# First stage of a fused layer: router with the tokens as weights, first root chain alone, eight row buffers, later tables

## The chip, the cores and the metric

One core of one Trainium2 chip runs the whole program. The metric is the device time of one launch in microseconds, median of three runs. Five engines work side by side: TensorE (PE; its weight loads are shown apart as PEld), VectorE (DVE), ScalarE (ACT), GpSimd (POOL) and SyncE (SP), which here issues nearly all DMAs. They meet only through semaphores.

## What is computed

A layer norm of 4096 tokens of width 256 feeds two branches: windowed attention with 16 heads, and a mixture of 16 experts with two chosen per token and one shared expert. The attention's output is multiplied by the SiLU of the other branch and added to the input.

```python
xn = layernorm(x)                                  # (16, 256, 256)
logits = xn @ router_w.T                           # 16 experts
idx = top_k(logits + router_bias, 2)               # chosen with the bias
w = softmax(logits)[idx]; w = w / w.sum()
ffn = sum_e w_e * (silu(xn @ Wu[e]) * (xn @ Wg[e])) @ Wd[e]
ffn += (silu(xn @ Su) * (xn @ Sg)) @ Sd            # the shared expert
q, k, v = split(xn @ w_qkv.T); q, k = rope(q), rope(k)
out = x + (softmax(mask(q k^T / sqrt(128))) v @ w_o.T) * silu(ffn)
```

## The kernel before, in words

The tokens are cut into 8 groups of 512 (`NG`, `GT`), each of 4 tiles of 128 tokens (`GJ`); two groups make a turn (`TURNS` = 4). The stages follow each other: the first stage (normalise, transpose, router logits), the shared expert with the routing tables beside it, the experts' slots, and attention with the gate, which is by far the longest.

The first stage, 0 to about 45 us, works like this. SP loads all eight groups of x; the constants (`keep`: identity, cos, sin, mask) and the small weights (`small_raw`: shared expert and router) are loaded between the fourth and the fifth group. VectorE takes the statistics of a turn's eight tiles (`stats`, L846), aggregates them (L856) and computes the reciprocal root in a chain of 13 dependent steps on 8 columns (L862 to L868). Between the steps of a turn's chain it puts the eight statistics of the next turn. It then normalises the turn's first group (L879); ScalarE normalises the second (`normalise_second`, L631). There are four buffers `xn` for the rows of a group, so a group waits for the store and the transposes of the group four before it.

For each group TensorE makes eight transposes of 128 x 128 into two banks (`x_transposed`, L1229), with the rows as weights and the identity moving. ScalarE copies the banks to `xT_raw` (`x_out`, L605); there are two such buffers, so the copy also waits for the store of the group two before it. The router (L1236) holds 16 columns of router weights still and moves the 512 tokens of `xT_raw`; that gives logits as 16 x 512, which ScalarE copies to `lgT` (`logits_out`, L621) and TensorE transposes back in four pieces (`logits`, L1245) into bank 3, tokens on partitions. The order on TensorE is written out by hand: transposes of group g + 1, router of g, logits of g - 1. SP stores the rows `xn` (L366) and the transposed groups (L370) as they get ready.

The shared stage starts when the first group's high and low halves are there (`x_hi`, L617; `x_lo`, L909; they come from the last two groups, which are still in `xT_raw`) and TensorE has left the first stage. Meanwhile VectorE starts a long dependent chain of routing (L936 and following) as soon as all logits are in bank 3. SP reloads the other groups (L380) and loads the expert weights `we` (L390) and the attention weights `qkv_raw` (L394) between the steps of this stage; the reloads wait for TensorE's progress. The expert stage needs the routing table, all stored rows and `we`. Its product L1368 also loads a 128 x 128 f32 tile for each piece of output, with 128 columns moving; it is named because it is a row of comparison. In f32 each product shows as two records, each with a weight load of its own.

Of the kernel before, what the change touches and what calls it, by code (L numbers as in the profile page):

```python
# [26 lines left out]
ALU = mybir.AluOpType  # L27
# [125 lines left out]
def build(nc, x, consts_keep, consts_route, small, we, wqkv, wv, wo, out):  # L153
# [8 lines left out]
    with ctx:  # L162
# [21 lines left out]
        with ExitStack() as low:  # L184
            sb(low, "we", [P, WE])
            sb(low, "slot_i", [P, ST], I32)
            sb(low, "eid_i", [P, ST], I32)
            sb(low, "qkv_raw", [P, QKV])
        with ExitStack() as low:
# [16 lines left out]
        with ExitStack() as a:  # L206
# [82 lines left out]
        for n in (  # L289
            "pool_carrier dve_carrier sp_carrier act_carrier "  # L290

            "keep_in route_in small_in small_hi small_lo we_in qkv_in x_in0 x_in1 x_in2 x_in3 a_stat a_aggr a_rstd a_norm0 a_norm1 "
            "a_xT a_raw a_rt a_rtev a_lg xn_out0 xn_out1 xn_out2 xn_out3 xT_out0 xT_out1 "

# [11 lines left out]
        a_norm = [s["a_norm0"], s["a_norm1"]]  # L306
        xn_out = [s[f"xn_out{i}"] for i in range(4)]
        xT_out = [s["xT_out0"], s["xT_out1"]]
# [35 lines left out]

        ROUTER_BANKS = (2, 5)


# [6 lines left out]
        def _(sp):  # L354

            for g in range(NG):
                if g == NG // 2:
                    sp.dma_start(m["keep"][:, :], consts_keep).then_inc(s["keep_in"], 16)
                    sp.dma_start(m["small_raw"][:, :], small).then_inc(s["small_in"], 16)
                sp.dma_start(m["xg"][:, g * GJ:(g + 1) * GJ, :], group_rows(x, g)).then_inc(x_in[g // 2], 16)  # L360
            sp.dma_start(m["route"][:, :], consts_route).then_inc(s["route_in"], 16)

            def store_xn(it, k):
                g = it * 4 + k
                sp.wait_ge(a_norm[k % 2], it * 2 + k // 2 + 1)
                sp.dma_start(group_rows(xn_rows, g), m["xn"][k][:, :, :]).then_inc(xn_out[k], 16)  # L366

            def store_xT(g, par):
                sp.wait_ge(s["a_raw"], g + 1)
                sp.dma_start(xT_groups[bass.ds(g, 1)].squeeze(0), m["xT_raw"][par][:, :, :]).then_inc(xT_out[par], 16)  # L370
# [131 lines left out]
        def _(pool):  # L502
# [21 lines left out]
            pool.wait_ge(s["b_tab"], 1)  # L524
            for k in range(4):
                pool.wait_ge(xn_out[k], 16 * NG // 4)
            half = CU // 2
# [25 lines left out]

            nc.gpsimd.memset(m["pT"][2][:, :, :, :], 0.0).then_inc(s["d_zero"], 1)

            def rope(r, par):
# [39 lines left out]
        def _(act):  # L596
# [22 lines left out]
            def logits_out(g):  # L619
                act.wait_ge(s["a_rt"], g + 1)  # L620
                nc.scalar.copy(m["lgT"][:, g % 2, :], bank[ROUTER_BANKS[g % 2]][0:E, :]).then_inc(s["a_rtev"], 1)  # L621

            def normalise_second(turn):

                g = 2 * turn + 1
                act.wait_ge(s["a_rstd"], RSTD_STEPS * (turn + 1))
                wait(act, xn_out[g % 4], 16 * (g // 4))
                wait(act, s["a_xT"], g - 3)
                for j in range(GJ):
                    c = turn % 2 * PAIR + GJ + j  # L630
                    last = nc.scalar.activation(m["xn"][g % 4][:, j, :], m["xg"][:, g * GJ + j, :], ACT.Identity,  # L631
                                                bias=m["shift"][:, c:c + 1], scale=m["rstd"][:, c:c + 1])
                last.then_inc(a_norm[1], 1)
# [6 lines left out]
            x_out(TURNS - 1, 0)  # L640
            logits_out(NG - 3)
            x_out(TURNS - 1, 1)
            act.wait_ge(s["a_raw"], NG)
            for i in range(2):
                logits_out(NG - 2 + i)
                x_hi(i, i)
# [190 lines left out]
        def _(dve):  # L837
# [3 lines left out]
            def stats(turn, j):  # L841

                if j == 0:
                    dve.wait_ge(x_in[turn], 32)
                    wait(dve, s["a_aggr"], turn - 1)
                ins = nc.vector.bn_stats(m["stats"][:, turn % 2 * PAIR + j, :], m["xg"][:, turn * PAIR + j, :])  # L846
                if j == PAIR - 1:
                    ins.then_inc(s["a_stat"], 1)

            def norm_turn(turn):  # L850
# [19 lines left out]
                for k, op in enumerate(ops):  # L870
                    op().then_inc(s["a_rstd"], 1)
                    if turn + 1 < TURNS and k < PAIR:
                        stats(turn + 1, k)
                    dve.wait_ge(s["a_rstd"], turn * RSTD_STEPS + k + 1)
                g = 2 * turn
                wait(dve, xn_out[g % 4], 16 * (g // 4))
                wait(dve, s["a_xT"], g - 3)
                for j in range(GJ):
                    last = ts(m["xn"][g % 4][:, j, :], m["xg"][:, g * GJ + j, :], mean[:, j:j + 1], y[:, j:j + 1], ALU.subtract, ALU.mult)  # L879
                last.then_inc(a_norm[0], 1)  # L880
# [47 lines left out]
            dve.wait_ge(s["b_const"], 5)  # L928
            dve.wait_ge(s["a_lg"], NG)
            for k in range(4):  # L930
                dve.wait_ge(xn_out[k], 16 * NG // 4)
            logits = bank[3][:, :].rearrange("p (t e) -> p t e", e=E)
# [150 lines left out]
            def weights_lo(n):  # L1083
                hi, lo = v_out_part(n)
                dve.wait_ge(s["w_hi"], QKV_PIECES + n + 1)
                tt(lo, m["d_stage"][V_OUT_STAGE[n]][:, :], hi.bitcast(F32), ALU.subtract).then_inc(s["w_lo"], 1)  # L1086

            nc.vector.memset(m["nmax"][1][:, :], 0.0).then_inc(s["out_st"], 16)
            mask = m["keep"][:, KEEP["mask"][0]:KEEP["mask"][1]]
# [122 lines left out]
        def _(pe):  # L1212
# [11 lines left out]
            def x_transposed(g):  # L1224
                k = g % 4
                pe.wait_ge(a_norm[g % 2], g // 2 + 1)
                for c in range(DC):
                    for j in range(GJ):
                        last = nc.tensor.transpose(bank[6 * (k % 2) + c][:, j * P:(j + 1) * P], m["xn"][k][:, j, c * P:(c + 1) * P], m["ident"])  # L1229
# [21 lines left out]
            pe.wait_ge(s["keep_in"], 16)  # L1251
            pe.wait_ge(s["small_in"], 16)
# [322 lines left out]
```

## Time and profile before

| what | us |
|---|---|
| median of 3 runs | 1279.61 (1279.32 to 1279.95) |
| the profiled execution | 1280.7, of which the span is 1278.6 |
| PE busy | 1235.6 (97% of the span) |
| DVE busy | 977.5 (76%) |
| ACT busy | 1029.3 (81%) |
| POOL busy | 859.8 (67%) |
| first stage, until the shared expert's first product | 45.37 |

Busy shares are averages over stages with different limits; what the change is worth is read from the first stage. PEclk is the granted TensorE clock as a share of 2.4 GHz, so 0.50 is 1.2 GHz. In this trace the first record of the granted clock comes at about 21.7 us; ahead of it the column is filled with 1.00. A PE record's duration holds a fixed tail behind the streaming of the columns, so the pace of a series is read from the starts: its whole length, less one duration, over the number of steps.

### The profile page before, as it was taken

To read this page: it belongs to the slowest core of one execution; us is meant where nothing else is said; L and a number is where in the kernel's file an instruction comes from. 1 tells how busy PE (TensorE), PEld (TensorE's weight loads), DVE (VectorE), ACT (ScalarE), POOL (GpSimd) and SP (SyncE) were. 2 spreads that over 40 slices of the span, in tenths; PEclk is the share of its full clock that TensorE was granted. 3 is DMA by queue.
4 is the path that set the end of the run, shared out by engine and by line. 5 is a ranking of instruction groups with operands and counts; after the bars stand their busy time and mean duration, and the time that the engine had idled before them with its cause. 6 is when DMAs were issued, how large, how long until landed. Compare 5 with 4: busy or idle time off the path is not lost. (4 is left out here: it accounts for less than half of the span.)

```text
span 1278.6 us, 26787 instructions
## 1 busy us (share of the span) xinstructions
PE 1235.6 (97%) x7445; PEld 1094.3 (86%) x7445; DVE 977.5 (76%) x3604; ACT 1029.3 (81%) x2863; POOL 859.8 (67%) x722
## 2 busy tenths in 40 slices
PE   4999999989999999999999999999999999999996
PEld 2578899968888888988889888889888898889885
DVE  7795455558888778877887888788878887888785
ACT  4656676689888888888888888888888888888884
POOL 0356666466876786678667866786678668766861
PEclk9999999999999999999999999999999999999999
DMA  8865655632211120112011202110211021101201
GB/s 301 306 209 182 195 168 172 148 105 64 57 23 48 35 60 14 48 40 57 15 49 39 56 15 64 41 38 15 64 49 32 15 64 52 27 14 48 64 15 42
DMA packets 119783, 97.48 MB, mean 76 GB/s; under 512 B 74208, under 2 KB 109152, under 8 KB 118880
## 3 DMA queue, kind: packets, MB, share of 16 engines
q1 hardware_dynamic: 112736, 76.99, 19.7%
q0 software_dynamic: 6912, 18.88, 6.1%
q8 instruction: 62, 1.02, 0.3%
q14 instruction: 73, 0.60, 0.2%
HBM read 55.00 MB, written 27.26 MB: 64 GB/s over the span
## 5 line engine op out<-in xcount | busy, mean ns | idle before, releaser
L561 POOL TENSOR_TENSOR rot<-rot,keep 128x512 f32<-128x512 f32 x256 | 333.4, 1302 | 232.6 <-ACT rot L752 230.3
L1218 PE MATMUL bank<-xb,wqkv_hi 128*128 128x512 f32 x1024 | 343.2, 416 | 0.0
L1104 DVE CUSTOM_DVE_ANT_0 p<-bank,keep 128x128 f32<-128x128 f32 (+1 forms) x512 | 145.6, 322 | 161.8 <-PE bank L1402 161.7
L1218 PE MATMUL bank<-wo_hi,ao 128*128 128x256 f32 x1024 | 256.7, 314 | 2.2 <-DVE ao L1182 2.1
L1126 DVE STREAM_TRANSPOSE pT<-p 32x64 f32<-32x64 f32 x1016 | 237.7, 234 | 19.4 <-ACT p L768 6.2
L761 ACT ACTIVATE p<-p,nmax 128x128 f32<-128x128 f32 (+1 forms) x512 | 213.1, 418 | 5.1 <-DVE nmax L1104 4.4
L751 ACT COPY rot<-bank 64x512 f32<-64x512 f32 x256 | 149.2, 583 | 83.9 <-PE bank L1218 80.0
L1218 PE MATMUL bank<-xb,wqkv_lo 128*128 128x512 f32 x512 | 203.2, 397 | 0.0
L768 ACT ACTIVATE p<-p,rsum 128x128 f32<-128x128 f32 (+1 forms) x512 | 191.5, 421 | 7.1 <-DVE wo_lo L1086 1.2
L1096 DVE TENSOR_TENSOR qcos<-bank,keep 128x512 f32<-128x512 f32 x256 | 175.7, 686 | 10.2 <-ACT rot L752 6.0
L1218 PEld LDWEIGHTS bank<-wo_hi,ao 128*128 128x128 f32 x1024 | 175.8, 189 | 4.6 <-DVE ao L1182 3.4
L566 POOL TENSOR_TENSOR q<-qcos,rot 128x512 f32<-128x512 f32 x128 | 166.0, 1297 | 18.8 <-POOL rot L561 0.5
L566 POOL TENSOR_TENSOR k<-qcos,rot 128x512 f32<-128x512 f32 x128 | 165.0, 1289 | 19.5 <-DVE qcos L1096 1.8
L1218 PEld LDWEIGHTS bank<-xb,wqkv_hi 128*128 128x128 f32 x1024 | 157.8, 191 | 1.0
L1218 PE MATMUL bank<-wv_hi,xb 128*128 128x512 f32 x384 | 151.6, 395 | 0.9 <-ACT v L756 0.9
L752 ACT COPY rot<-bank 64x512 f32<-64x512 f32 x256 | 147.9, 578 | 3.1
L1218 PE MATMUL bank<-wo_lo,ao 128*128 128x256 f32 x512 | 144.0, 281 | 0.0
L806 ACT CAST ao<-bank 128x256 fp32r<-128x256 f32 x256 | 93.1, 364 | 46.9 <-PE bank L1458 46.9
L1457 PE MATMUL bank<-pT,v 128*128 128x192 f32 x512 | 125.7, 326 | 2.4 <-DMA pT<-turned 1.7
L1402 PE MATMUL bank<-k,q 128*128 128x192 f32 x512 | 126.1, 328 | 0.0
L1127 DVE STREAM_TRANSPOSE turned<-p 128x288 f32<-128x288 f32 x254 | 121.6, 479 | 3.4
L1401 PEld LDWEIGHTS bank<-k,q 128*128 128x128 f32 x512 | 95.4, 189 | 31.2 <-POOL k L566 10.6
(169 smaller groups left out, 2481.7 us busy)
## 6 DMA issues: line engine op xcount, KB each, us to landing
slot_rows<-yc SPq DMA_DIRECT2D x80, 128.0 KB, 2.3
pT<-turned SPq DMA_DIRECT2D x635, 16.0 KB
we<-in_we SPq DMA_DIRECT2D x6, 1024.0 KB, 6.6
pT<-turned SPq DMA_DIRECT2D x381, 8.0 KB
qkv_raw<-in_wqkv SPq DMA_DIRECT2D x9, 512.0 KB, 6.0
xg<-in_x SPq DMA_DIRECT2D x8, 512.0 KB, 9.6
xn_rows<-xn SPq DMA_DIRECT2D x8, 512.0 KB, 5.0
xT_groups<-xT_raw SPq DMA_DIRECT2D x8, 512.0 KB, 4.0
```

What stands on the lines that cost most here:

```text
L561: nc.gpsimd.tensor_tensor(rot, rot, sin, ALU.mult).then_inc(s["d_sin"], 1)
L566: nc.gpsimd.tensor_tensor(m["qk"][head_par][par][:, :], m["qcos"][:, :], m["rot"][par][:, :], ALU.add).then_inc(s["d_rope"], 1)
L751: nc.scalar.copy(m["rot"][b][0:64, :], bank[b][64:128, :])
L752: nc.scalar.copy(m["rot"][b][64:128, :], bank[b][0:64, :]).then_inc(s["d_qs"], 1)
L761: last = nc.scalar.activation(m["p"][par][:, cols], m["p"][par][:, cols], ACT.Exp, bias=m["nmax"][par][:, k:k + 1], scale=-1.0, accum_out= ...
L768: last = nc.scalar.activation(m["p"][par][:, cols], m["p"][par][:, cols], ACT.Copy, scale=m["rsum"][par][:, k:k + 1])
L1096: tt(m["qcos"][:, :].rearrange("p (b n) -> p b n", b=2), bank[par][:, :].rearrange("p (b n) -> p b n", b=2), cos, ALU.mult).then_inc(s["d_ ...
L1104: last = nc.vector.tensor_tensor_reduce(out=m["p"][par][:, cols], in0=bank[2 + par][:, cols], in1=mask[:, cols], scale=-SCALE, scalar=3e38 ...
L1126: nc.vector.transpose(m["pT"][n % 3][rows, i:i + 7:6, b, :], p[rows, i:i + 7:6, :])
L1218: last = mm(dst, w[a], v[b], start=start and i == 0, stop=stop and i == 2, skip_group_check=shared_bank)
L1402: mm(bank[2 + b][:, 128:320], q[:, at + 128:at + 256], k[:, at + 64:at + 256], start=True, stop=True).then_inc(s["d_s"], 1)
L1457: mm(to[:, 0:192], v[:, 2 * b, col:col + HD], pT[:, 0:6, b, :], start=True, stop=False, skip_group_check=True)
```

## The change

The router's operands are exchanged. Each tile of 128 tokens of `xT_raw` is loaded as weights and the 16 columns of router weights move; the logits land in bank 3 with the tokens on partitions. `lgT`, ScalarE's copies of it and the transposes back are gone. In the first turn VectorE runs the root chain alone and takes the second turn's statistics behind it; the third and fourth turns' statistics stay interleaved. Statistics of the first turn wait for each group of x by itself. There are eight buffers `xn`: four new ones lie where `qkv_raw` is loaded later, and the waits for free buffers are gone. SP loads the first two groups, then the identity and the router weights alone, then the other groups, the shared weights and the route table; the rest of `keep` follows behind the last store of a transposed group. The rows of groups 0 to 3 are stored in the first stage, those of 4 to 7 behind the reloads of the shared stage, and the loads of `we` behind those. VectorE and GpSimd get a wait for the rest of `keep` ahead of the attention stage.

```diff
+                xn_late = [sb(early_rows, f"xn{i}", [P, GJ, D]) for i in range(4, NG)]
...
-                m["xn"] = [sb(a1, f"xn{i}", [P, GJ, D]) for i in range(4)]
-                sb(a1, "lgT", [E, 2, GT])
+                m["xn"] = [sb(a1, f"xn{i}", [P, GJ, D]) for i in range(4)] + xn_late
...
         def _(sp):
-            for g in range(NG):
-                if g == NG // 2:
-                    sp.dma_start(m["keep"][:, :], consts_keep).then_inc(s["keep_in"], 16)
-                    sp.dma_start(m["small_raw"][:, :], small).then_inc(s["small_in"], 16)
-                sp.dma_start(m["xg"][:, g * GJ:(g + 1) * GJ, :], group_rows(x, g)).then_inc(x_in[g // 2], 16)
+            load_x(0, s["x_first"])
+            load_x(1, x_in[0])
+            sp.dma_start(m["keep"][:, 0:P], consts_keep[:, 0:P]).then_inc(s["ident_in"], 16)
+            sp.dma_start(m["small_raw"][:, RT:SMALL_W], small[:, RT:SMALL_W]).then_inc(s["router_in"], 16)
+            for g in range(2, NG):
+                load_x(g, x_in[g // 2])
+            sp.dma_start(m["small_raw"][:, 0:RT], small[:, 0:RT]).then_inc(s["small_in"], 16)
             sp.dma_start(m["route"][:, :], consts_route).then_inc(s["route_in"], 16)
...
-            with sp.Fori(0, NG // 4) as it:
-                for k in range(4):
-                    store_xn(it, k)
-                    store_xT(it * 4 + k, k % 2)
+            for g in range(NG):
+                store_xT(g, g % 2)
+                if 2 <= g < 6:
+                    store_xn(g - 2)
+            sp.dma_start(m["keep"][:, P:KEEP_W], consts_keep[:, P:KEEP_W]).then_inc(s["keep_in"], 16)
...
-            for n in range(2):
-                load_we(n)
             for i in range(2, NG):
                 load_xT(i, i % 2)
+                if i < 4:
+                    for g in (4, 6) if i == 2 else (5, 7):
+                        store_xn(g)
                 if i >= 4:
                     shared_store(i - 4, LAST + i - 4 if i < 6 else i - 6, i % 2)
-                if i < 2 + WE_LOADS - 2:
-                    load_we(i)
+                if i < 6:
+                    for n in ((), (0, 1), (2, 3), (4, 5))[i - 2]:
+                        load_we(n)
...
             def norm_turn(it):
                 x_out(it, 0)
-                if it > 0:
-                    logits_out(2 * it - 1)
                 normalise_second(it + 1)
                 x_out(it, 1)
-                logits_out(2 * it)
...
             def stats(turn, j):
-                if j == 0:
+                if turn == 0 and j % GJ == 0:
+                    dve.wait_ge((s["x_first"], x_in[0])[j // GJ], 16)
+                elif j == 0:
...
-                    if turn + 1 < TURNS and k < PAIR:
+                    if 0 < turn < TURNS - 1 and k < PAIR:
                         stats(turn + 1, k)
...
-                wait(dve, xn_out[g % 4], 16 * (g // 4))
-                wait(dve, s["a_xT"], g - 3)
...
             for turn in range(TURNS):
                 norm_turn(turn)
+                if turn == 0:
+                    for j in range(PAIR):
+                        stats(1, j)
...
             def router(g):
                 pe.wait_ge(s["a_raw"], g + 1)
-                for c in range(DC):
-                    last = mm(bank[ROUTER_BANKS[g % 2]][0:E, :], m["small_raw"][:, RT + c * E:RT + (c + 1) * E], m["xT_raw"][g % 2][:, c, :],
-                              start=c == 0, stop=c == DC - 1)
-                last.then_inc(s["a_rt"], 1)
-
-            def logits(g):
-                pe.wait_ge(s["a_rtev"], g + 1)
                 for j in range(GJ):
                     at = (g * GJ + j) * E
-                    last = nc.tensor.transpose(bank[3][:, at:at + E], m["lgT"][:, g % 2, j * P:(j + 1) * P], m["ident"][0:E, 0:E])
-                last.then_inc(s["a_lg"], 1)
+                    for c in range(DC):
+                        last = mm(bank[3][:, at:at + E], m["xT_raw"][g % 2][:, c, j * P:(j + 1) * P], m["small_raw"][:, RT + c * E:RT + (c + 1) * E],
+                                  start=c == 0, stop=c == DC - 1, skip_group_check=True)
+                last.then_inc(s["a_rt"], 1)
...
             for g in range(NG):
                 if g + 1 < NG:
                     x_transposed(g + 1)
                 router(g)
-                if g > 0:
-                    logits(g - 1)
-            logits(NG - 1)
```

## Rows read from the trace of the kernel before

**Rows 1.** the page's first line

```profile
span 1278.6 us, 26787 instructions
```

**Rows 2.** table of stages: stretch, each engine's busy us, PEclk, DMA share, GB/s

```profile
22.70:45.40 22.70, 21.87 (x110) 9.87 (x109) 15.79 (x65) 18.52 (x35) 0.00 (x0) 1.00 0.86 314
45.40:94.00 48.60, 44.70 (x247) 36.27 (x247) 45.27 (x60) 27.56 (x46) 26.81 (x19) 1.00 0.65 229
94.00:119.00 25.00, 24.67 (x170) 21.32 (x168) 12.30 (x14) 16.33 (x29) 14.21 (x11) 1.00 0.52 186
```

**Rows 3.** timeline of TensorE, 16 to 45.4: start us, us, what

```profile
16.55 3.65 PE L1229 MATMUL bank<-keep,xn 128*128 128x128 f32 x16 [16.55 <-DVE xn L879]
32.89 1.09 PE L1229 MATMUL bank<-keep,xn 128*128 128x128 f32 x8
33.91 1.89 PE L1236 MATMUL bank<-xT_raw,small_raw 128*16 128x512 f32 x4
36.08 1.09 PE L1229 MATMUL bank<-keep,xn 128*128 128x128 f32 x8
45.37 0.50 PE L1218 MATMUL bank<-xT,small_hi 128*128 128x512 f32 x1
```

**Rows 4.** timeline of VectorE, first 75 us

```profile
6.25 2.71 DVE L846 BATCH_NORM_STATS2 stats<-xg 128x6 f32<-128x256 f32 x8 [6.10 <-DMA xg<-in_x]
16.32 0.63 DVE L856 BATCH_NORM_AGGREGATE mv<-stats 128x2 f32<-128x6 f32 x8
21.26 1.38 DVE L879 TENSOR_SCALAR xn<-xg,mv,rstd 128x256 f32<-128x256 f32 x4
29.41 0.17 DVE L862 TENSOR_SCALAR vare<-mv 128x8 f32<-128x8 f32 x1
32.04 1.38 DVE L879 TENSOR_SCALAR xn<-xg,mv,rstd 128x256 f32<-128x256 f32 x4
```

**Rows 5.** view of the tile xg: its loads

```profile
DMA to landing us min/median/max: 4.1/9.6/12.5
```

**Rows 6.** timeline of ScalarE, 30 to 46

```profile
33.13 2.07 ACT L631 ACTIVATE xn<-xg,shift,rstd 128x256 f32<-128x256 f32 x4
40.77 1.07 ACT L605 COPY xT_raw<-bank 128x512 f32<-128x512 f32 x2 [1.16 <-DMA xT_groups<-xT_raw]
```

**Rows 7.** timeline of weight loads, 24 to 45 and 131 to 138

```profile
26.15 0.32 PEld L1245 LDWEIGHTS bank<-keep,lgT 16*128 16x128 f32 x4 [0.85 <-issue]
...
132.01 1.83 PEld L1368 LDWEIGHTS bank<-xsT,wug 128*128 128x128 f32 x8
...
135.49 0.97 PEld L1368 LDWEIGHTS bank<-xsT,wug 128*128 128x128 f32 x8
```

**Rows 8.** views of single lines: ns min/median/max, first and last start

```profile
L1229 PE MATMUL bank<-keep,xn x16: 421/421/447, 16.5 to 19.8; 128*128 128x128 f32 x16
L1229 PE MATMUL bank<-keep,xn x48: 272/273/332, 22.7 to 40.1; 128*128 128x128 f32 x48
L1236 PEld LDWEIGHTS bank<-xT_raw,small_raw x32: 92/97/151, 20.1 to 43.3; 128*16 128x16 f32 x32
L1236 PE MATMUL bank<-xT_raw,small_raw x32: 592/593/1036, 20.1 to 43.8; 128*16 128x512 f32 x32
L1245 PEld LDWEIGHTS bank<-keep,lgT x32: 133/136/138, 26.2 to 45.2; 16*128 16x128 f32 x32
L1368 PEld LDWEIGHTS bank<-xsT,wug x13: 192/333/337, 130.7 to 133.5; 128*128 128x128 f32 x13
L1368 PEld LDWEIGHTS bank<-xsT,wug x619: 186/192/192, 134.8 to 254.5; 128*128 128x128 f32 x155
```

**Rows 9.** table of stretches, TensorE alone, around the low clock

```profile
16.50:20.10 3.60, 3.55 (x16) 1.00 0.97 326
126.60:130.20 3.60, 0.46 (x5) 1.00 0.97 336
131.00:134.30 3.30, 3.30 (x18) 0.50 0.61 186
```

More of the change, by code:

```diff
@@ L187, in build @@
             sb(low, "eid_i", [P, ST], I32)
+            with ExitStack() as early_rows:
+                xn_late = [sb(early_rows, f"xn{i}", [P, GJ, D]) for i in range(4, NG)]
             sb(low, "qkv_raw", [P, QKV])
@@ L290, in build @@
             "pool_carrier dve_carrier sp_carrier act_carrier "
-            "keep_in route_in small_in small_hi small_lo we_in qkv_in x_in0 x_in1 x_in2 x_in3 a_stat a_aggr a_rstd a_norm0 a_norm1 "
-            "a_xT a_raw a_rt a_rtev a_lg xn_out0 xn_out1 xn_out2 xn_out3 xT_out0 xT_out1 "
+            "ident_in router_in keep_in route_in small_in small_hi small_lo we_in qkv_in x_in0 x_first x_in1 x_in2 x_in3 a_stat a_aggr a_rstd a_norm0 a_norm1 "
+            "a_xT a_raw a_rt xn_out0 xn_out1 xT_out0 xT_out1 "
             "sx_in0 sx_in1 a_xhi a_xlo a_ug a_sil a_h a_hhi a_hlo a_y a_yev ys_out0 ys_out1 "
@@ L306, in build @@
         a_norm = [s["a_norm0"], s["a_norm1"]]
-        xn_out = [s[f"xn_out{i}"] for i in range(4)]
+        xn_out = [s[f"xn_out{i}"] for i in range(2)]
         xT_out = [s["xT_out0"], s["xT_out1"]]
@@ L354, in _, with load_x, store_xn @@
         def _(sp):
-            for g in range(NG):
-                if g == NG // 2:
-                    sp.dma_start(m["keep"][:, :], consts_keep).then_inc(s["keep_in"], 16)
-                    sp.dma_start(m["small_raw"][:, :], small).then_inc(s["small_in"], 16)
-                sp.dma_start(m["xg"][:, g * GJ:(g + 1) * GJ, :], group_rows(x, g)).then_inc(x_in[g // 2], 16)
+            def load_x(g, sem):
+                sp.dma_start(m["xg"][:, g * GJ:(g + 1) * GJ, :], group_rows(x, g)).then_inc(sem, 16)
+            load_x(0, s["x_first"])
[5 more added lines that the diff above has]
+            sp.dma_start(m["small_raw"][:, 0:RT], small[:, 0:RT]).then_inc(s["small_in"], 16)
             sp.dma_start(m["route"][:, :], consts_route).then_inc(s["route_in"], 16)
[L363 to L366, printed above, removed]
+            def store_xn(g):
+                sp.wait_ge(a_norm[g % 2], g // 2 + 1)
+                sp.dma_start(group_rows(xn_rows, g), m["xn"][g][:, :, :]).then_inc(xn_out[g // 4], 16)
             def store_xT(g, par):
                 sp.wait_ge(s["a_raw"], g + 1)
-                sp.dma_start(xT_groups[bass.ds(g, 1)].squeeze(0), m["xT_raw"][par][:, :, :]).then_inc(xT_out[par], 16)
-            with sp.Fori(0, NG // 4) as it:
-                for k in range(4):
-                    store_xn(it, k)
-                    store_xT(it * 4 + k, k % 2)
+                sp.dma_start(xT_groups[g], m["xT_raw"][par][:, :, :]).then_inc(xT_out[par], 16)
+            for g in range(NG):
[3 more added lines that the diff above has]
+            sp.dma_start(m["keep"][:, P:KEEP_W], consts_keep[:, P:KEEP_W]).then_inc(s["keep_in"], 16)
             def load_xT(i, par):
@@ L524, in _ @@
             pool.wait_ge(s["b_tab"], 1)
-            for k in range(4):
-                pool.wait_ge(xn_out[k], 16 * NG // 4)
+            for k in range(2):
+                pool.wait_ge(xn_out[k], 16 * NG // 2)
             half = CU // 2
@@ L554, in _ @@
             nc.gpsimd.memset(m["pT"][2][:, :, :, :], 0.0).then_inc(s["d_zero"], 1)
+            pool.wait_ge(s["keep_in"], 16)
             def rope(r, par):
@@ L626, in normalise_second @@
                 act.wait_ge(s["a_rstd"], RSTD_STEPS * (turn + 1))
-                wait(act, xn_out[g % 4], 16 * (g // 4))
-                wait(act, s["a_xT"], g - 3)
                 for j in range(GJ):
                     c = turn % 2 * PAIR + GJ + j
-                    last = nc.scalar.activation(m["xn"][g % 4][:, j, :], m["xg"][:, g * GJ + j, :], ACT.Identity,
+                    last = nc.scalar.activation(m["xn"][g][:, j, :], m["xg"][:, g * GJ + j, :], ACT.Identity,
                                                 bias=m["shift"][:, c:c + 1], scale=m["rstd"][:, c:c + 1])
@@ L640, in _ @@
             x_out(TURNS - 1, 0)
-            logits_out(NG - 3)
             x_out(TURNS - 1, 1)
@@ L644, in _ @@
             for i in range(2):
-                logits_out(NG - 2 + i)
                 x_hi(i, i)
@@ L875, in norm_turn @@
                 g = 2 * turn
-                wait(dve, xn_out[g % 4], 16 * (g // 4))
-                wait(dve, s["a_xT"], g - 3)
                 for j in range(GJ):
-                    last = ts(m["xn"][g % 4][:, j, :], m["xg"][:, g * GJ + j, :], mean[:, j:j + 1], y[:, j:j + 1], ALU.subtract, ALU.mult)
+                    last = ts(m["xn"][g][:, j, :], m["xg"][:, g * GJ + j, :], mean[:, j:j + 1], y[:, j:j + 1], ALU.subtract, ALU.mult)
                 last.then_inc(a_norm[0], 1)
@@ L928, in _ @@
             dve.wait_ge(s["b_const"], 5)
-            dve.wait_ge(s["a_lg"], NG)
-            for k in range(4):
-                dve.wait_ge(xn_out[k], 16 * NG // 4)
+            dve.wait_ge(s["a_rt"], NG)
+            dve.wait_ge(xn_out[0], 16 * NG // 2)
             logits = bank[3][:, :].rearrange("p (t e) -> p t e", e=E)
@@ L1086, in weights_lo @@
                 tt(lo, m["d_stage"][V_OUT_STAGE[n]][:, :], hi.bitcast(F32), ALU.subtract).then_inc(s["w_lo"], 1)
+            dve.wait_ge(s["keep_in"], 16)
             nc.vector.memset(m["nmax"][1][:, :], 0.0).then_inc(s["out_st"], 16)
@@ L1228, in x_transposed @@
                     for j in range(GJ):
-                        last = nc.tensor.transpose(bank[6 * (k % 2) + c][:, j * P:(j + 1) * P], m["xn"][k][:, j, c * P:(c + 1) * P], m["ident"])
+                        last = nc.tensor.transpose(bank[6 * (g % 2) + c][:, j * P:(j + 1) * P], m["xn"][g][:, j, c * P:(c + 1) * P], m["ident"])
                 last.then_inc(s["a_xT"], 1)
```

9 lines of the change are left out of this document (2 added, 7 removed).

## The prediction, made before the changed kernel was seen

> **What bounds the kernel now.** I read the page first: the span is 1278.6 us [rows 1], and the profiled execution took 1280.7 us, 1.1 us above the median of 1279.61; the rest lies around the span. The sum below is made in the trace and added to the median. Next comes the table of stages [rows 2]: the change touches 22.7 to 45.4 us and what lies before. There TensorE is busy for 21.87 of 22.70 us. After it VectorE (45.27 of 48.60) and TensorE (44.70) are both nearly full, then TensorE alone (24.67 of 25.00), so a later or earlier start of the shared stage is passed on almost whole to the end. The number to find is the shift of that start.
>
> The third view is the timeline of TensorE [rows 3]. It has nothing until 16.55 us. From there one group follows the other in the same order: eight transposes, a router, four small transposes of the logits. One group takes 36.08 - 32.89 = 3.19 us: 1.02 until the router starts (33.91) and 2.17 for the router and the logits. The last logits end where the shared stage's first product starts, at 45.37, and VectorE's routing chain starts behind them. So two things bound the stage: when the first transposes can start, and TensorE's time for a group.
>
> **The first turn.** Before, VectorE waits until 6.25 for two groups of x, and its root chain is interleaved with the second turn's statistics [rows 4]. The fastest load of x landed after 4.1 us [rows 5]; issued at the start of the queue, it is there by about 4.9. Eight statistics take 2.71, so 0.34 each: four run from 4.9 while the second group lands, four from 6.25 to 7.65. Aggregation takes 0.63. The chain without statistics is that of the last turn, 29.41 to 32.04, so 2.63; normalising takes 1.38. Sum: 7.65 + 0.05 + 0.63 + 0.05 + 2.63 + 1.38 = 12.4, and the transposes start at about 12.5, 4.05 us sooner than 16.55. The statistics that were interleaved now stand alone: 12.4 + 2.71 = 15.1. The second turn then goes as before, where it took 22.64 - 16.32 = 6.32 (21.26 + 1.38 = 22.64), so its rows are ready at 21.5. Of the 4.05 us only 1.1 are left from there on, for the last turn too (33.4 becomes 32.3).
>
> **Buffers, tables and queues.** Eight row buffers take away waits for stores and transposes. No idle time stands before a normalisation in the trace, so I cost this at nothing. On SP's queue four row stores go behind the first two reloads of the shared stage, the expert weights go behind those, and most of the constants behind the last transposed group. The DMA engines are 0.65 busy from 45.4 to 94 [rows 2], the rows and weights are read only after 119, and the new waits on the constants stand later still, ahead of the rope work; if this cover were gone, one 512 KB store in front of a reload would cost about 1.7 us at the 314 GB/s of the first stage [rows 2]. One wait could get shorter: ScalarE's last copy waited 1.16 us for a store [rows 6], as two row stores fewer are ahead of it. ScalarE also loses the eight copies of the logits. Both count only if TensorE is not last.
>
> **The router.** Before: four passes with 512 columns each. Now: eight products of two passes, so 16 loads of 128 x 128 f32, with 16 columns moving behind each. No row shows that pair. The nearest is the expert product, which also loads 128 x 128 f32 for a few columns (128): its loads follow each other every (0.97 - 0.19) / 7 = 0.111 us when the clock is high and every (1.83 - 0.33) / 7 = 0.214 us when it is low [rows 7, 8]. There the moving columns take as long as the load, so the row gives an upper bound for a load, plus an eighth of it if the 16 columns do not hide. From below, the loads of the small transposes come every (0.32 - 0.14) / 3 = 0.06 us; but each lasts 136 ns against 192 for the expert's, so they are another kind of load. I take the expert's: 16 x 0.111 = 1.8 us for a router at the high level (1.0 to 2.0), 16 x 0.214 to 0.241 = 3.4 to 3.9 at the low one; I take 3.5. At the high level that saves 0.4 of 2.17 us in a group. At the low level it adds 1.3.
>
> Does a load slow down with the clock, or only the product? Loads of 128 columns last 192 ns at the high and 333 at the low level; those of the old router, of 16 columns, 97 and 151 [rows 8]. The difference for 112 columns is 95 and 182 ns, so the load itself doubles. The Trainium skill (TensorE: Matmul & The Clock Gate, LDWEIGHTS) gives a load as its columns divided by 1.2 GHz, 107 ns, at either level; by that a low router would take about 1.9 us and the whole stage would end about where it ends now. The rows speak for the doubling, and I go by them.
>
> **The clock.** This decides. The first 16 transposes run back to back for 3.55 of 3.60 us and never leave the low level: each lasts 421 ns, against 273 for the same instruction after 22 us [rows 8, 9]. (The granted clock is printed as 1.00 there; the durations tell.) The rise to 2.4 GHz comes only when the 512-column router has run for over a microsecond: its first record still takes 1036 ns, the median 593 [rows 8], and from 22.7 on all is high. So the only stretch of this trace in which TensorE does transposes alone stays at 1.2 GHz, however full it looks, and it was the old router that raised the clock. The change removes it and puts loads with 16 moving columns in its place, while the transposes stay. I expect that nothing in the new first stage raises the clock.
>
> The sum at the low level: eight transposes take 8 x 0.215 = 1.72 (3.65 less 0.42 for 15 steps), a group 5.22. Groups 0 and 1 and router 0: 12.5 + 3.44 + 3.5 = 19.4. The third group waits for 21.65, its transposes end at 23.4. Then follow seven routers and five sets of transposes: 24.5 + 8.6 = 33.1, end 56.5. That is 11.1 us after 45.37. VectorE and ScalarE are done long before, so TensorE is what is late. The first products of the shared stage then start low: such a stretch lasts 3.3 us in the row at 131 [rows 9] and costs half of it, 1.65, of which about 1 hides behind VectorE's routing chain, as it starts at the same moment; I add 0.7. Sum: +11.8, so **1291.4 us**. With 3.4 to 3.9 for the router and 0 to 1.7 for the start it is +10.4 to +15.6, 1290 to 1295.
>
> **Rivals.** (1) *The clock rises all the same*, because TensorE then works with hardly a pause. For it: at 131 it was low behind a stretch with hardly any instruction, 0.46 of 3.60 us from 126.6 on [rows 9]. Against it: the 16 transposes. (The same page of the Trainium skill, Why this matters for your kernels, promises the full clock to a TensorE that is kept busy without gaps; by that rule this rival holds, and the 3.6 us of transposes may be too short to deny it.) Then a group takes 1.02 + 1.8 = 2.85. Router 1 starts when ScalarE has copied its group: the shift is ready at 21.5 - 1.4 = 20.1, then 2.07 and 1.07 [rows 6], so 23.25; seven routers and five sets of transposes more make 12.6 + 5.1, end 41.0. ScalarE's chain from its last normalisation on (33.13 before, 32.3 - 1.4 = 30.9 now) allows no better than 30.9 + (45.37 - 33.13) - 1.16 = 42.0 if nothing else in it shrinks. Between the two, 41.6: 3.8 us sooner, 1275.8 us. (2) *It rises and falls again* in the pause that the change makes: TensorE has nothing between the first router (19.4 at the latest) and 21.65. A low stretch of 3.3 us then costs 1.65 of the 3.8: 1277.5 us, which is no difference by the bound below. (3) *It is high for a part of the groups only*: each group that is low costs 5.22 - 2.85 = 2.4 more than in (1), two to five of eight give 1281 to 1288. (4) *The change doesn't do what it says*: the load, not the clock, could be hidden by TensorE's pulling it ahead; at 0.06 a load the low group takes 2.7 and the stage ends as in (1). I hold it to be part of (1)'s chance.
>
> **How the numbers follow.** Low throughout 0.48; rival 1 (with 4) 0.29; rival 2 0.12; rival 3 0.11. This kernel's measurements can tell 0.2 percent, 2.6 us, from no change. Faster: rival 1 and a little of 2, 0.31. Same: most of rival 2 and the lowest end of 3, 0.13. Slower: 0.56. The likeliest case alone is 1290 to 1295; the range has to reach over rival 1, from 1275.6, and up to 1294; it leaves out the slow end of the forecast and the best of rival 1.
>
> **What would show it.** First transposes at 12.5, not 16.55: the first turn is right. The second turn's rows at 21.5: the statistics cost what they did. Transposes of 421 ns after 22 us, router loads near 333 ns and 5.2 us from group to group, the end at 56 to 57: the forecast. Transposes of 273 ns and groups of 2.9 to 3.1 us, ending near 42: rival 1; the same with a few of 421 after 21.6: rival 2. I am wrong in the mechanism if the transposes are at 273 ns while only loads and 16-column products stand between them; wrong in a size if they are at 421 but a group takes far from 5.2.

## The result, and the profile after

The changed kernel takes 1289.32 us (median, 1288.55 to 1290.84) against 1279.46 us for the kernel before on the same chip (1279.02 to 1279.95): a ratio of 1.0079, 95% interval 1.0067 to 1.0091. It is 9.9 us slower. The forecast was 1291.4 us. The profiled execution took 1290.84 us; its page begins, against [rows 1], with a span that is 10.3 us longer:

```profile
span 1288.9 us, 26854 instructions
```

Table of stages of the changed kernel, columns as in [rows 2], with the stretches moved to where its own stages lie:

```profile
12.50:22.00 9.50, 7.38 (x35) 7.31 (x36) 9.25 (x49) 3.71 (x8) 0.00 (x0) 1.00 0.67 245
22.00:55.00 33.00, 33.00 (x159) 32.93 (x158) 15.30 (x57) 16.20 (x27) 0.00 (x0) 1.00 0.51 188
55.00:104.00 49.00, 45.36 (x237) 36.78 (x238) 42.60 (x59) 24.59 (x42) 25.49 (x19) 1.00 0.74 261
```

TensorE is busy for all of 33.00 us, and so are its weight loads (32.93, the second pair of numbers), which took 9.87 of 22.70 before [rows 2]. VectorE and ScalarE do less than half. The stage is TensorE's alone. Its timeline, to be read against [rows 3]:

```profile
12.64 3.65 PE L1228 MATMUL bank<-keep,xn 128*128 128x128 f32 x16 [12.64 <-DVE xn L876]
16.08 3.43 PE L1237 MATMUL bank<-small_raw,xT_raw 128*128 128x16 f32 x16
21.49 1.97 PE L1228 MATMUL bank<-keep,xn 128*128 128x128 f32 x8 [1.98 <-DVE xn L876]
...
26.56 1.95 PE L1228 MATMUL bank<-keep,xn 128*128 128x128 f32 x8
28.30 3.43 PE L1237 MATMUL bank<-small_raw,xT_raw 128*128 128x16 f32 x16
31.58 1.95 PE L1228 MATMUL bank<-keep,xn 128*128 128x128 f32 x8
...
48.36 6.85 PE L1237 MATMUL bank<-small_raw,xT_raw 128*128 128x16 f32 x32
55.04 1.20 PE L1218 MATMUL bank<-xT,small_hi 128*128 128x512 f32 x2
...
59.89 0.63 PE L1218 MATMUL bank<-xT,small_hi 128*128 128x512 f32 x2
```

The first transposes begin 3.9 us earlier (12.64 against 16.55). The pause of 1.98 us behind the first router ends when the second turn's rows are there. From then on a group takes 31.58 - 26.56 = 5.02 us: 1.74 for the transposes and 3.28 for the router, 3.19 in all before. The shared stage begins at 55.04, not at 45.37. Its first pairs of products still take 1.20 and 1.05 us; from 59.89 on they take 0.63.

VectorE, timeline, against [rows 4], and the start of its routing chain in the kernel before:

```profile
4.83 2.94 DVE L845 BATCH_NORM_STATS2 stats<-xg 128x6 f32<-128x256 f32 x8 [4.69 <-DMA xg<-in_x]
...
11.12 1.38 DVE L876 TENSOR_SCALAR xn<-xg,mv,rstd 128x256 f32<-128x256 f32 x4
...
20.05 1.38 DVE L876 TENSOR_SCALAR xn<-xg,mv,rstd 128x256 f32<-128x256 f32 x4
...
55.33 0.07 DVE L934 MEMSET endsA<- 128x8 f32 x1 [2.22 <-PE bank L1237]
55.36 0.69 DVE L935 TENSOR_TENSOR lb<-bank,route 128x512 f32<-128x512 f32 x1
```

```profile
45.59 0.69 DVE L936 TENSOR_TENSOR lb<-bank,route 128x512 f32<-128x512 f32 x1
```

The first turn's rows begin at 11.12 us, the second turn's at 20.05 (21.26 before). VectorE's routing chain starts at 55.36, 9.77 us later than before (45.59), and what it waited for is the router. Last, the views of single lines, against [rows 8]:

```profile
L1228 PE MATMUL bank<-keep,xn x64: 421/421/477, 12.6 to 48.1; 128*128 128x128 f32 x64
L1237 PEld LDWEIGHTS bank<-small_raw,xT_raw x128: 287/333/337, 15.9 to 54.8; 128*128 128x128 f32 x128
```

Every transpose of the stage takes 421 ns or more. Before, that held for the first 16 only, and the later 48 took 273. The loads of the router take 333 ns, what [rows 8] has for such a load at the low level of the clock. So the whole stage ran at 1.2 GHz. The PEclk column of the table above shows 1.00 for it only because the first record of the clock in this trace comes at about 59.4 us, and ahead of it the column is filled with 1.00. A later run (the added products ahead of the first transposes only) has the level on record; there the same transposes again take 421 ns and the same loads 333, and PEclk is 0.50:

```profile
24.00:54.00 30.00, 30.00 (x145) 30.00 (x144) 13.25 (x48) 14.55 (x24) 0.00 (x0) 0.50 0.56 205
```

The theory, then: the new router costs 9.9 us because TensorE stays at 1.2 GHz with it. Its rivals: 128 held columns cost this much at any level; the clock was only not raised early enough; the other three parts (the root chain, the eight buffers, the order of loads and stores) cost something. The runs follow. Each was timed beside the kernel before on the same chip, which took 1279.5 to 1280.0 us there; ratios are to that.

### The profile page after: what moved, and what is told of

It is laid out like the page before. It is cut to its first block and busy times, and to the rows that moved or that the text cites. A ratio compares the mean times of both kernels' runs of the same rounds, so it can differ in the third digit from the quotient of the medians.

```text
span 1288.9 us, 26854 instructions
## 1 busy us (share of the span) xinstructions
PE 1249.5 (97%) x7509; PEld 1122.9 (87%) x7509; DVE 975.3 (76%) x3604; ACT 1025.7 (80%) x2855; POOL 860.0 (67%) x722
## 3 DMA queue, kind: packets, MB, share of 16 engines
q8 instruction: 62, 1.02, 0.3%
```

## Experiments: one part at a time

**The old router back** in the changed kernel:

```diff
+                    last = mm(bank[ROUTER_BANKS[g % 2]][0:E, :], m["small_raw"][:, RT + c * E:RT + (c + 1) * E], m["xT_raw"][g % 2][:, c, :],
...
-                        last = mm(bank[3][:, at:at + E], m["xT_raw"][g % 2][:, c, j * P:(j + 1) * P], m["small_raw"][:, RT + c * E:RT + (c + 1) * E],
...
+                if g > 0:
+                    logits(g - 1)
```

> The changed kernel with the router of before put back (16 columns held, 512 moving, its logits copied out by ScalarE and transposed), the other three parts kept. Theory (the new router keeps TensorE at 1.2 GHz and that is the whole loss): the granted clock rises in the stage as in the kernel before; the third group's transposes begin at about 21.5 us (22.73 before) and six groups then take at most the 22.6 us that they took before, so the shared stage begins at 41.5 to 44.2 us and the time is 1275.5 to 1278.5 us. Rival (the other three parts cost something, by their stores or their later tables): the shared stage begins after 45.4 us and the time is over 1280 us.

Measured: 1280.03 us, ratio 1.0003 (0.9993 to 1.0013). Timeline of TensorE:

```profile
16.16 2.99 PE L1246 MATMUL bank<-xT_raw,small_raw 128*16 128x512 f32 x4
21.44 1.66 PE L1239 MATMUL bank<-keep,xn 128*128 128x128 f32 x8 [2.29 <-DVE xn L887]
23.08 2.94 PE L1246 MATMUL bank<-xT_raw,small_raw 128*16 128x512 f32 x4
...
26.30 1.09 PE L1239 MATMUL bank<-keep,xn 128*128 128x128 f32 x8
...
45.15 0.73 PE L1229 MATMUL bank<-xT,small_hi 128*128 128x512 f32 x2
```

The loss is gone, so it lay in the router. The expected gain did not come either: with the first transposes 3.96 us earlier than before (12.59), the stage ends 0.2 us earlier. Two things ate it here. The third group's transposes wait for the second turn's rows (2.29 us of pause), and TensorE then runs slowly, the next router 2.94 us against 1.89 in [rows 3]. Only from 26.30 on do transposes take 1.09 again. The section on the early start adds a third.

**The new router alone** in the kernel before:

```diff
-                last = mm(bank[ROUTER_BANKS[g % 2]][0:E, :], m["small_raw"][:, RT + c * E:RT + (c + 1) * E], m["xT_raw"][g % 2][:, c, :],
...
+                        last = mm(bank[3][:, at:at + E], m["xT_raw"][g % 2][:, c, j * P:(j + 1) * P], m["small_raw"][:, RT + c * E:RT + (c + 1) * E],
...
-                if g > 0:
-                    logits(g - 1)
```

> The kernel before with the new router alone: the root chain, the four buffers of rows and the order of the loads as before. Theory (the new router is the loss): the first transposes begin at 16.55 us as before, TensorE then works at 1.2 GHz without a pause for the 40.4 us that it worked in the changed kernel, the shared stage begins at about 57 us, and the time is 1291 to 1292.5 us. Rival (the loss is in the other three parts): the shared stage begins at about 45 us and the time is 1279 to 1280 us.

Measured: 1290.22 us, ratio 1.0085 (1.0063 to 1.0107). Timeline of TensorE:

```profile
15.49 3.65 PE L1219 MATMUL bank<-keep,xn 128*128 128x128 f32 x16 [15.49 <-DVE xn L869]
18.94 1.90 PE L1228 MATMUL bank<-small_raw,xT_raw 128*128 128x16 f32 x16
21.60 1.22 PE L1219 MATMUL bank<-keep,xn 128*128 128x128 f32 x8 [0.76 <-DVE xn L869]
23.24 3.60 PE L1228 MATMUL bank<-small_raw,xT_raw 128*128 128x16 f32 x16 [0.42 <-ACT xT_raw L604]
...
55.15 1.20 PE L1208 MATMUL bank<-xT,small_hi 128*128 128x512 f32 x2
```

The router alone makes the whole loss. But the end, 55.15, lies 2 us below what was expected, for two reasons. The first transposes came 1.06 us earlier than in the profile of the kernel before (15.49 against 16.55; the section on the early start returns to it). And the second row shows that this first router took 1.90 us, not 3.43: TensorE had done nothing but 16 transposes by then, and the clock was up. So the third group began at 21.60, when its rows were there, and from then on the run goes as in the changed kernel (21.49 and 55.04). The clock fell behind that pause, and the next router took 3.60 us. So the clock can rise behind transposes alone, which the forecast had denied; behind the pause the groups of transposes and the new router ran at the low level to the end of the stage.

## Experiments: the clock by itself

Products of 512 bf16 columns, whose results nobody reads, were added to TensorE's order. **Ahead of the first transposes only:**

```diff
+            def warm(n):
+                for _ in range(n):
+                    mm(bank[2][:, :], m["warm_w"][:, :], m["warm_v"][:, :], start=True, stop=True)
+
+            pe.wait_ge(s["warm_in"], 2)
+            warm(34)
             pe.wait_ge(s["ident_in"], 16)
```

> The changed kernel with 34 products of 512 bf16 columns on TensorE ahead of its first transposes, into a bank that the stage doesn't use; nothing else. Theory (transposes and the new router cannot hold the clock): the clock is raised when the first transposes come and falls again; the third group still waits for its rows at 21.5 us, so the shared stage begins at about 55 us and the time is 1288.5 to 1290.5 us. Rival (the clock only has to be raised once; it stays up while TensorE is kept busy): a load takes about 0.11 us instead of 0.205, a group about 2.9 us instead of 5.0, the shared stage begins at about 41 us and the time is 1275 to 1277 us.

Measured: 1291.29 us, ratio 1.0090 (1.0072 to 1.0108). Timeline of TensorE:

```profile
14.80 1.96 PE L1241 MATMUL bank<-small_raw,xT_raw 128*128 128x16 f32 x16 [0.29 <-ACT xT_raw L617]
21.43 1.97 PE L1232 MATMUL bank<-keep,xn 128*128 128x128 f32 x8 [4.67 <-DVE xn L880]
23.19 3.47 PE L1241 MATMUL bank<-small_raw,xT_raw 128*128 128x16 f32 x16
...
54.98 1.20 PE L1222 MATMUL bank<-xT,small_hi 128*128 128x512 f32 x2
```

The first router takes 1.96 us here, the second 3.47: the same 16 loads and products at two levels. Behind the pause of 4.67 us the clock is low and does not come back until the stage ends, at 54.98 as expected (the time is 0.8 us above what was expected). That it only has to be raised once falls, with the reservation that a pause lay between.

**In the pause and in every group too**, 4 products in each, then 8:

```diff
                 router(g)
+                warm(20 if g == 0 else 4)
```

> The same 34 products ahead of the first transposes, 20 more behind the first group's router (where TensorE waits for rows) and 4 behind every later one. Theory (the clock is the cause): the clock is 2.4 GHz through the stage, the loads of 128 columns follow each other at about 0.11 us, a group takes about 2.9 us and 0.85 us of added products, so the shared stage begins at 42 to 44.5 us and the time is 1276 to 1279 us. Rival (128 held columns cost 0.205 us each whatever the clock): loads stay at 0.2 us, a group takes 5 us and 0.85 us more, the shared stage begins after 58 us and the time is over 1291 us.

Measured with four: 1282.60 us, ratio 1.0030 (1.0012 to 1.0049), shared stage at 53.15. Neither the theory's time nor the rival's came. The table of stretches of the profiled execution, which took 1285.6 us, says what happened (columns as in [rows 2]):

```profile
24.00:41.00 17.00, 17.00 (x71) 13.93 (x72) 7.11 (x39) 6.18 (x12) 0.00 (x0) 0.50 0.55 203
41.00:53.00 12.00, 12.00 (x100) 10.51 (x99) 6.01 (x10) 7.87 (x10) 0.00 (x0) 1.00 0.58 203
```

With the pause filled, the clock still fell, in the middle of work, and stayed at 1.2 GHz (0.50) for 17 us in which TensorE had no gap; then it rose and stayed, with the same four products in each group. The rival that a filled TensorE keeps its clock falls, now without so long a pause: gaps of 0.35 and 0.55 us are left ahead of the fall, and the next run has the same ones (0.34 and 0.55) and keeps the clock.

The times of this one kernel point the same way. Its eleven executions range from 1279.10 us, with a mean granted clock of 0.997, to 1292.73 us, with 0.985, and on the whole the lower the clock, the longer the time. The program is the same in all of them, and the kernel before, timed beside it, spread over 5.3 us, so much of the 13.6 us between the two ends goes with the clock.

> As e4_warm_groups, where the clock fell to 1.2 GHz at 23.85 us and rose again at 40.92 us with the same four added products in each group, but with eight. Theory (the wide products hold the clock, and four in a group are too few to do it each time): no stretch at 1.2 GHz behind the first rise, loads at about 0.11 us throughout, a group 4.3 us, the shared stage begins at about 50 us and the time is about 1284 to 1286 us. Rival (the clock fell there for another reason): it falls again, and the shared stage begins after 58 us with a time over 1292 us.

Measured with eight: 1285.50 us, ratio 1.0049 (1.0033 to 1.0065). View of the router's line, and timeline of TensorE:

```profile
L1241 PEld LDWEIGHTS bank<-small_raw,xT_raw x128: 186/192/192, 14.4 to 49.3; 128*128 128x128 f32 x128
```

```profile
28.83 1.89 PE L1250 MATMUL bank<-warm_v,warm_w 128*128 128x512 bf16 x8
30.55 1.04 PE L1232 MATMUL bank<-keep,xn 128*128 128x128 f32 x8
31.42 1.86 PE L1241 MATMUL bank<-small_raw,xT_raw 128*128 128x16 f32 x16
33.13 1.89 PE L1250 MATMUL bank<-warm_v,warm_w 128*128 128x512 bf16 x8
...
51.00 0.82 PE L1222 MATMUL bank<-xT,small_hi 128*128 128x512 f32 x2
```

Here the theory's time came, in three executions. No load of the router took longer than 192 ns. A group's own work takes 33.13 - 30.55 = 2.58 us, of which the router 1.71, that is 0.107 for a load; the changed kernel had 5.02, 3.28 and 0.205. This settles the cause: the same router in the same order costs nearly twice as much at 1.2 GHz, and with 110 products added (34, 20 and 7 x 8) the kernel is 3.8 us faster than the changed kernel without them (1285.50 against 1289.32; ratios 1.0049 and 1.0079). At 2.4 GHz the new router is the cheaper one, 2.58 against 3.19 us for a group. Part of that may be the neighbourhood: the transposes take 0.87 us here and 1.02 before. The router alone takes 1.71, against 2.17 with its logits before. The eight products in each group, with which the clock stayed up, cost 1.72 us, more than the 0.61 that a group gains.

## Experiments: what the early start can bring

**The old router with the idle time filled** (34 products ahead, 20 in the pause), and **the same products ahead of the kernel before** (46, nothing else):

```diff
                 router(g)
+                if g == 0:
+                    warm(20)
```

> The changed kernel with the router of before, as in e1_old_router, and products of 512 bf16 columns where TensorE has nothing to do: 34 ahead of the first transposes, 20 behind the first group's router. In e1_old_router the third group began at 21.44 us, but at 1.2 GHz, and the clock rose at 25.23 us. Theory (the other three parts gained nothing there because the clock rose late): the clock is 2.4 GHz from the first transposes on, the fourth group's transposes begin at 24.7 to 25 us instead of 26.30, the shared stage at 43.5 to 44 us instead of 45.15, and the time is 1278 to 1279 us. Rival (the rows of the third turn or the copies of ScalarE set the pace, not TensorE's clock): the shared stage begins at 45 us as before and the time is 1279.5 to 1280.5 us.

> The kernel before with 46 products of 512 bf16 columns ahead of its first transposes, nothing else. Theory (in the kernel before the second turn's rows, ready at 22.64 us, start the six groups that set the stage, and the clock is up by then anyway): the first two groups run at 2.4 GHz and TensorE then waits for those rows, the shared stage begins at 45.2 to 45.5 us and the time is 1279 to 1280 us. Rival (the slow first two groups hold the stage back): the shared stage begins at 43.7 us or earlier and the time is under 1278.2 us.

Measured: 1279.94 us (1.0001, 0.9991 to 1.0010) and 1279.38 us (1.0006, 0.9993 to 1.0019). The first rows of the shared stage, the first kernel's and then the second's, the latter with its third group ahead:

```profile
44.11 0.74 PE L1233 MATMUL bank<-xT,small_hi 128*128 128x512 f32 x2
```

```profile
21.57 1.09 PE L1234 MATMUL bank<-keep,xn 128*128 128x128 f32 x8 [1.98 <-DVE xn L884]
23.22 3.49 PE L1241 MATMUL bank<-xT_raw,small_raw 128*16 128x512 f32 x4 [0.56 <-ACT xT_raw L610]
...
45.85 0.73 PE L1223 MATMUL bank<-xT,small_hi 128*128 128x512 f32 x2
```

With the clock up throughout, the shared stage of the first kernel starts at 44.11 us, 1.3 earlier than in the profile before; that is about what its theory expected, but the time is the rival's, and can't be told from no change. In the kernel before, fast first groups bring nothing in the time: TensorE waits for the second turn's rows (1.98 us). The clock outlasted that pause, as the third group's transposes still took 1.09 us; it fell at about 23.1 and cost the next router 1.6 us (3.49 against 1.89), although the old router stood in every group. Without that the shared stage would have started at about 44.2, an estimate from these rows, and so where it starts in the first kernel.

So how much of the 1.3 us is due to the three parts? VectorE's first chain, in the profile of the kernel before and then in that of the new router alone, which has the same first turn and the same loads:

```profile
10.87 0.43 DVE L846 BATCH_NORM_STATS2 stats<-xg 128x6 f32<-128x256 f32 x1 [1.03 <-DMA xg<-in_x]
```

```profile
9.83 0.42 DVE L836 BATCH_NORM_STATS2 stats<-xg 128x6 f32<-128x256 f32 x1
```

In the profile before, VectorE waited 1.03 us for a load of the second turn, and everything behind moved by as much. In the two other profiles with the old first turn there is no such wait: the first transposes come at 15.49 and 15.47 us, the third group's at 21.60 and 21.57. In the nine profiles with the new first turn the third group's come at 21.04 to 21.49, in six of them at 21.42 or later. Against a first turn without the wait the early start is thus worth 0.1 to 0.6 us, which fits a time that did not change. How often the wait occurs, three profiles don't show.

**The new router where it is cheap:** in the kernel with the old router and the idle time filled (the 34 and 20 products stay), first in the last group alone, so that only the transposes of the seventh group's logits stand behind the last router and no copy is waited for, then in every odd group:

```diff
                 x_hi(i, i)
+                if i == 0:
+                    logits_out(NG - 2)
...
-                router(g)
+                (router_last if g == NG - 1 else router)(g)
```

> As e5_old_router_warm, but the last group alone has the new router, so that its logits need neither the copy nor the transposes that stand between the last router and the shared stage, and ScalarE's first copy to fp32r stands ahead of the copy of the seventh group's logits. Theory (a single group of 16 moving columns does not cost the clock): the last router and the transposes of the seventh group's logits end the stage, 0.7 us earlier than in e5_old_router_warm, at 42.8 to 43.3 us, and the time is 1277.2 to 1278.4 us. Rival (the clock falls as soon as the 512-column router ends): the first products of the shared stage take 0.63 us and more each instead of 0.4, and the time is 1279 us or more.

> The kernel of e6_last_group_new once more, since its interval reached to both sides of no change. Theory (the stage ends 2 us earlier than before, 43.41 us against 45.37, and nothing later gives it back): 1277 to 1278.5 us, a ratio of 0.998 to 0.999 to the kernel before. Rival (the later stages give it back, by their waits for loads): a ratio of 1.000.

> As e6_last_group_new, but all four odd groups have the new router and the four even ones that of before. Theory (what holds the clock is the wide products between the narrow ones, and every other group is enough): no stretch at 1.2 GHz in the stage, a pair of groups takes about 6.0 us instead of 6.4, the shared stage begins at 42.0 to 42.6 us (43.41 in e6_last_group_new), and the time is 1276.5 to 1278 us. Rival (the wide products of every group are needed): the clock falls in the stage as in e4_warm_groups, the shared stage begins after 44.5 us, and the time is over 1279.5 us.

Measured: last group, 1278.42 us (0.9994, 0.9980 to 1.0007) and again 1278.29 us (0.9990, 0.9981 to 0.9999); odd groups, 1278.05 us (0.9989, 0.9980 to 0.9999). The shared stage begins at 43.41, 43.43 and 43.63 us. The shared stage's first products in the first of these profiles, then stretches with the low clock in the second and in the third:

```profile
43.41 0.73 PE L1235 MATMUL bank<-xT,small_hi 128*128 128x512 f32 x2
...
44.91 0.63 PE L1235 MATMUL bank<-xT,small_hi 128*128 128x512 f32 x2
```

```profile
44.60:48.00 3.40, 3.40 (x10) 2.62 (x9) 3.23 (x6) 0.00 (x0) 0.00 (x0) 0.50 0.00 0
```

```profile
26.40:29.80 3.40, 3.40 (x6) 0.68 (x5) 3.06 (x21) 2.87 (x7) 0.00 (x0) 0.50 0.48 171
```

In the second profile the clock fell just behind the narrow group, in the first it did not (pairs of products 0.63 us); whether the narrow group was the reason isn't shown. The last group's exchange brought the 0.7 us that was expected (44.11 to 43.41). With odd groups the clock fell once and one old router took 1.5 us longer, so neither expectation held whole: the end was 1 us late, the time 0.05 us above what was expected. The three ratios put both versions 0.06 to 0.11 percent below the kernel before, about 1 us; the first interval reaches over 1, the other two end just below it, so a gain is likely but narrow. The second run of the last-group kernel came in as its theory expected, and its interval excludes the rival's 1.000 only just. What of the 1.7 to 2.0 us by which the stage starts earlier is the missing wait of 1.03 us, and what the later stages give back, these runs don't separate.

## Why the prediction was right, and where it was not

**The time.** 1289.32 us lies 2.1 us below the forecast and 0.7 below the 1290 to 1295 of the likeliest case. It lies inside the closing range, but that range is 18 us wide and holds rival 1 as well; what tells the two apart is the stage, which went as the forecast had it: transposes at 421 ns after 22 us, loads at 333, and a group of 5.02 us.

**The first turn**: transposes at 12.5 were predicted and came at 12.64; the second turn's rows at 21.5 came at 21.43 (20.05 + 1.38), the third group at 21.49 instead of 21.65. Right.

**Buffers, tables and queues** were costed at nothing. The old router put back leaves all of them in place, with a ratio of 1.0003 (up to 1.0013). No net cost can be told.

**The load doubles with the clock**: right, 192 ns in the run with eight products and 333 ns here, 0.107 and 0.205 from one to the next. The Trainium skill (TensorE: Matmul & The Clock Gate, LDWEIGHTS) gives 107 ns for 128 columns; the pace at the high level agrees with that, the pace at the low one, which this stage has, does not.

**The clock**: the stage ran at 1.2 GHz, as forecast. One reason given for it fell. The forecast read the first 16 transposes as work that cannot raise the clock, and the old router as what had raised it; in the kernel with the new router alone 16 transposes raised it by themselves. The Trainium skill (TensorE: Matmul & The Clock Gate, Part 4: PE-mode transpose) says that the full clock does not engage for transposes; that run does not agree (first router 1.90 us). So that the first router ran low in the changed kernel was not certain beforehand. What decided came later: with the new router in every group, and fewer than the eight added products, no profile kept the high level through the stage. With the old router put back, and nothing else changed, the clock was up from about 25.2 us to the end of the stage (45.15 against 55.04). It isn't proof against a fall either: in the kernel before with products ahead it fell for one router.

**Rival 1** rested on TensorE's being kept busy. It fell: from 22 to 55 us TensorE was busy for 33.00 of 33.00 us and stayed low, and so it was with four products in 17 us without a gap. The Trainium skill's rule of a TensorE that is kept busy (TensorE: Matmul & The Clock Gate, Why this matters for your kernels) is not borne out by this trace. Its condition aside, rival 1's group of 2.85 us (its terms, 1.02 + 1.8, make 2.82) was itself too dear: 2.58 were measured, beside the added products. What rivals 2 and 3 describe did occur, in relatives of the kernel: a fall in the pause with the products ahead only, and a level that was high for a part of the groups with four products in each.

**The term that was mis-sized** is the router at the low level, taken as 3.5 us: "16 x 0.214 to 0.241 = 3.4 to 3.9". It takes 3.28, below both ends. The row used, [rows 7], is a load with 128 columns moving behind it; with 16 the loads follow each other every 0.205 us, so nothing had to be added for columns that don't hide. Seven routers x 0.22 make 1.5 us: the stage ended at 55.04 instead of 56.5.

**The low start of the shared stage** was put at 0.7 us. The span grew by 10.3 us and the start moved by 9.67, which leaves 0.6 for it and for all that comes later. The sum, +11.8, was thus 1.5 us too high in the trace; the medians differ by 9.9.

**The early start**, 3.9 us, was worth 1.2 to the rows of the second turn (1.1 predicted: 22.64 became 21.43), and 0.2 to the end of the stage even with the old router, since the pause that it opened left the third group at 1.2 GHz. But the 1.1 was right by luck: 1.03 us of it is the wait for x in the one profile before, which the prediction's rows leave out. Against the other two profiles with the old first turn it is 0.1 here. That an earlier start of the shared stage is passed on almost whole isn't shown either: the later start was (9.67 us, 9.9 in the medians), the 1.3 us of the old router with the idle time filled was not.

## What to carry to other kernels

Price a rewrite of TensorE's work at both levels of its clock, and ask of what is removed whether it was keeping the clock up: here fewer moving columns meant a group of 2.58 us at 2.4 GHz but 5.02 at 1.2, against 3.19 before. A TensorE without gaps is no proof of the high level; read it from the duration of an instruction that occurs at both levels (here a transpose, 273 or 421 ns). An earlier start of the first turn is worth only what the next turn's rows gain by it, and the pause that it opens has a price of its own. Look at the front of more than one profile before you price it: a wait of 1.03 us for a load stood in one of three.

## What the runs showed of the hardware that was not expected

The level isn't a function of the work alone. With four wide products in each group the clock was 0.50 for 17 us and then 1.00 for the rest of the stage, the work being the same. One kernel, profiled on two chips, ran the first products of its shared stage at 1.00 once and at 0.50 the other time (44.6 to 48.0 us). And 16 transposes in a row, 3.65 us, were followed by the high level in the kernel with the new router alone, but not in the changed kernel, where the router behind them took 3.43 us instead of 1.90. Which activity is enough was not tried further and stays open.
